# Small inputs on a second queue, more input buffers, and a new order for the first six tiles of a fused convolution block

## The diff under test

The vectors and the Toeplitz matrix are loaded by ScalarE's queue. The other loads of the start get a new order on SyncE; x gets 4 slots for 3, and the transposed tiles get 3 for 2. The work on tiles 0 to 5 and on the weight products stands in a new order in the lists of TensorE, ScalarE and VectorE. The loops over the later tiles are as before.

```diff
@@ -43,7 +43,7 @@
 assert all(t // 2 == unit[0] // 2 for unit in UNITS for t in unit)
 assert [t for unit in UNITS for t in unit] == list(range(TILES))
 
-X_SLOTS, XW_SLOTS, RES_SLOTS = 3, 2, 5
+X_SLOTS, XW_SLOTS, RES_SLOTS = 4, 3, 5
 TAPS = [(0, -1), (0, 1), (-1, -1), (-1, 0), (-1, 1), (1, -1), (1, 0), (1, 1)]
 CONV_STEPS = KC * len(TAPS)
 PASSES = [(0, 0), (1, 0), (0, 1)]
@@ -253,12 +253,6 @@
                 wait_for(sp, out_added, o, KC, stop)
                 sp.dma_start(rows_of(out, o)[:, slice(first, stop)], xres_sb[:, o % 2, slice(first, stop), 0:npx(o)]) \
                     .then_inc(out_stored[o % 2], 16)
-            def load_vec():
-                sp.dma_start(vecs[:, :], vec).then_inc(vecs_loaded, 16)
-
-            def load_toep():
-                sp.dma_start(toep_sb[:, :, :], toep).then_inc(toep_loaded, 16)
-
             def load_pi():
                 sp.dma_start(r_pi[:, :, :].rearrange("p k n -> p (k n)"), raw_pi).then_inc(pi_loaded, 16)
 
@@ -269,27 +263,25 @@
                 sp.dma_start(raw2[:, :], raw_w2).then_inc(raw2_loaded, 16)
 
             load_xw(0)
-            load_vec()
+            load_xw(1)
+            load_x(0)
+            load_x(1)
+            load_raw1()
             load_pi()
-            load_toep()
-            load_x(0)
-            load_xw(1)
-            load_x(1)
+            load_xw(2)
+            load_raw2()
             load_x(2)
-            load_xw(2)
+            load_x(3)
+            load_x(4)
             load_xw(3)
-            load_raw1()
-            load_x(3)
-            load_raw2()
+            load_xw(4)
+            load_x(5)
+            load_xw(5)
+            load_xw(6)
             load_xres(0)
             load_xres(1)
-            load_xw(4)
-            load_xw(5)
-            load_x(4)
-            load_x(5)
             load_x(6)
             load_x(7)
-            load_xw(6)
             load_xw(7)
             for n in range(5, TILES + LAST_LAG):
                 if n > 5:
@@ -453,29 +445,29 @@
                 mm(t1_ps[0][:, 0:256], zeros[:, 0:128], zeros[:, 0:256], start=True, stop=True)
             z_stage(0)
             z_stage(1)
+            make_w1(0)
             t1_stage(0)
-            z_stage(2)
             t1_stage(1)
-            make_w1(0)
             make_w1(1)
-            make_b1()
             make_p(0)
             make_p(1)
+            z_stage(2)
+            make_b1()
+            make_w2(0)
             z_stage(3)
-            make_w2(0)
+            t1_stage(2)
+            z_stage(4)
+            w1_stage(0, 0, KE)
             make_w2(1)
-            z_stage(4, 0, 1)
-            t1_stage(2)
-            z_stage(4, 1, 2)
-            w1_stage(0, 0, KE)
+            z_stage(5)
+            make_b_out()
             t1_stage(3)
-            make_b_out()
-            z_stage(5)
+            w1_stage(1, 0, 1)
             post_stage(0)
             w2_stage(0)
-            w1_stage(1, 0, KE)
+            w1_stage(1, 1, KE)
+            t1_stage(4)
             post_stage(1)
-            t1_stage(4)
             w2_stage(1)
             for n in range(6, TILES + LAST_LAG):
                 t, s, u = n, n - 1, n - FF_LAG
@@ -576,37 +568,45 @@
                 act.wait_ge(w2_made, b + 1)
                 activation(flat(w2_hl[0])[:, b * 512:(b + 1) * 512], out_ps2[:, b, :], ACT.Copy) \
                     .then_inc(w2_copied, 1)
+            def load_vec():
+                act.dma_start(vecs[:, :], vec).then_inc(vecs_loaded, 16)
+
+            def load_toep():
+                act.dma_start(toep_sb[:, :, :], toep).then_inc(toep_loaded, 16)
+
+            load_vec()
+            load_toep()
             bn_root()
             affine(0)
             res_high(0)
             affine(1)
             res_high(1)
+            copy_w1(0)
             take_t1(0)
             take_t1(1)
             affine(2)
-            affine(3)
-            copy_w1(0)
+            copy_post()
             copy_w1(1)
-            gelu1(0)
             copy_p()
             res_high(2)
+            gelu1(0)
+            copy_w2(0)
+            affine(3)
+            take_t1(2)
+            affine(4)
             res_high(3)
-            copy_post()
-            copy_w2(0)
-            copy_w2(1)
-            affine(4)
-            take_t1(2)
             gelu2(0, 0)
             gelu2(0, 1)
+            res_high(4)
+            copy_w2(1)
+            affine(5)
+            gelu1(1)
             take_t1(3)
-            gelu1(1)
-            res_high(4)
-            affine(5)
-            affine(6)
-            res_high(5)
             gelu2(1, 0)
             gelu2(1, 1)
+            res_high(5)
             take_t1(4)
+            affine(6)
             gelu1(2)
             for n in range(6, TILES + LAST_LAG):
                 t, s, g, u = n, n - 1, n - FF_LAG + 1, n - FF_LAG
@@ -755,44 +755,41 @@
 
             dve.wait_ge(vecs_loaded, 16)
             bn_program()
-            split_pi()
             res2(0)
             res_low(0)
             res2(1)
+            split_pi()
+            split_w1(0)
             res_low(1)
-            taps(0, 0, 7)
+            taps(0, 0, 8)
+            taps(1, 0, 1)
             res2(2)
-            taps(0, 7, 8)
-            taps(1, 0, 2)
+            taps(1, 1, 2)
+            split_w1(1)
+            split_post()
+            res_low(2)
             split_g1(0)
-            split_w1(0)
+            res2(3)
+            taps(1, 2, 4)
             take_b1()
-            split_w1(1)
-            res2(3)
-            taps(1, 2, 3)
-            res_low(2)
+            taps(1, 4, 6)
+            res2(4)
+            taps(1, 6, 8)
+            split_w2(0)
             res_low(3)
-            taps(1, 3, 5)
-            split_w2(0)
-            split_post()
-            taps(1, 5, 7)
+            res_low(4)
+            split_g2(0, 0)
+            res2(5)
             split_w2(1)
-            taps(1, 7, 8)
-            res2(4)
-            split_g2(0, 0)
+            split_g1(1)
+            take_b_out()
             split_g2(0, 1)
-            taps(2, 0, 1)
-            take_b_out()
-            taps(2, 1, 2)
-            split_g1(1)
-            res_low(4)
-            res2(5)
+            taps(2, 0, 4)
             add_out(0)
-            taps(2, 2, 4)
-            res_low(5)
             split_g2(1, 0)
             taps(2, 4, 5)
             split_g2(1, 1)
+            res_low(5)
             taps(2, 5, 8)
             for n in range(6, TILES + LAST_LAG):
                 t, u, o = n, n - FF_LAG, n - LAST_LAG
```

## The computation

```python
h = (x - bn_mean) * (bn_gamma * rsqrt(bn_var + eps)) + bn_beta
h = irfft2(rfft2(h, norm='ortho') * (alpha_real + 1j * alpha_imag), norm='ortho')
res2 = h
t = conv1x1(h, pi_w, pi_b)
y = gelu(dwconv3(t, dw_w, dw_b))
y = conv1x1(y, fpw_w, fpw_b)
y = gelu(conv1x1(y, ffn1_w, ffn1_b))      # 256 -> 512 channels
y = conv1x1(y, ffn2_w, ffn2_b)            # 512 -> 256
h = conv1x1(y, po_w, po_b) + res2
out = conv1x1(h, post_w, post_b) + x
```

## Baseline

| | |
|---|---|
| measured, median of 3 | 271.26 us |
| the profiled execution's own time | 271.24 us |
| its span on the slowest core (core 1) | 269.5 us |
| spans of cores 0 to 7 | 263.0, 269.5, 268.5, 262.7, 264.6, 266.2, 264.0, 268.9 us |
| mean granted TensorE clock of cores 0 to 7 | 0.994, 0.981, 0.981, 0.994, 0.987, 0.987, 0.987, 0.981 |
| core 1, busy: TensorE, VectorE, ScalarE | 257.9 (96%), 225.8 (84%), 161.2 us (60%) |
| core 1, HBM read and written | 21.90 MB, 6.55 MB |

### Profiler output for the unedited kernel

The page is one execution under the profiler, slowest core; times in us unless marked ns, Lnnn a source line. Parts: engine busy times, 40 slices in busy tenths (PEclk is TensorE's granted clock), DMA queues, the critical chain, the costliest instruction groups (busy, mean ns, idle before and its releaser), DMA issues.

```text
span 269.5 us, 3511 instructions; the slowest of 8 cores (262.7 to 269.5 us)
## 1 busy us (share of the span) xinstructions
PE 257.9 (96%) x1310; PEld 226.3 (84%) x1310; DVE 225.8 (84%) x282; ACT 161.2 (60%) x234; POOL 1.5 (1%) x7
## 2 busy tenths in 40 slices
PE   8698699999999999999999999999999999999995
PEld 6594588998888888888888889888888888888895
DVE  2569769999979999789997899998899957889732
ACT  4365557978347748558385693756937377363550
POOL 2000000000000000000000000000000000000000
PEclk9769899999999999999999999999999999999999
DMA  6959935009207217154062450521204022040311
GB/s 129 267 137 267 253 105 200 4 7 259 77 0 219 73 33 210 53 156 139 5 213 73 102 194 2 170 73 73 73 2 147 0 75 73 0 146 2 122 74 49
DMA packets 13979, 28.67 MB, mean 106 GB/s; under 512 B 1107, under 2 KB 11979, under 8 KB 13835
## 3 DMA queue, kind: packets, MB, share of 16 engines
q1 hardware_dynamic: 13963, 28.45, 36.6%
HBM read 21.90 MB, written 6.55 MB: 106 GB/s over the span
## 4 chain that ended last, share of the span: by engine, by line
PE 85%; DMA 11%; ACT 2%; SPq 1%; issue 1%; DVE 0%
PE out_ps L318 39%; PE f_ps L318 25%; PE t_ps L318 10%; PE z_ps L338 8%; DMA raw<-in_raw_w 5%; DMA xw_sb<-in_xw 3%; DMA x_sb<-in_x 2%; PE f_ps L435 1%; PE out_ps L395 1%; ACT x_sb L507 1%; ACT acc_sb L531 1%; SPq L238 0%; ACT t_sb L529 0%; SPq L244 0%; DVE xres_sb L748 0%
## 5 line engine op out<-in xcount | busy, mean ns | idle before, releaser
L723 DVE SCALAR_TENSOR_TENSOR acc_sb<-t_sb,vecs,acc_sb 128x960 f32<-128x960 f32 (+2 forms) x144 | 129.3, 955 | 0.7 <-ACT t_sb L529 0.5
L557 ACT ACTIVATE g_sb<-f_ps,b 128x480 f32<-128x480 f32 (+1 forms) x56 | 35.7, 640 | 37.5 <-PE f_ps L318 37.3
L318 PE MATMUL f_ps<-g_h,w_h 128*128 128x480 f32 (+1 forms) x112 | 42.2, 377 | 1.4 <-issue 0.9
L318 PE MATMUL f_ps<-g_h,w_l 128*128 128x480 f32 (+1 forms) x112 | 41.4, 370 | 0.0
L318 PE MATMUL out_ps<-g_l,w_h 128*128 128x480 f32 (+1 forms) x112 | 41.4, 369 | 0.0
L318 PE MATMUL out_ps<-g_h,w_l 128*128 128x480 f32 (+1 forms) x112 | 41.3, 369 | 0.0
L318 PE MATMUL f_ps<-g_l,w_h 128*128 128x480 f32 (+1 forms) x112 | 41.3, 369 | 0.0
L318 PE MATMUL out_ps<-g_h,w_h 128*128 128x480 f32 (+1 forms) x112 | 41.1, 367 | 0.0
L737 DVE TENSOR_TENSOR g_l<-g_sb,g_h 128x960 fp32r<-128x960 f32 (+1 forms) x28 | 30.9, 1108 | 10.6 <-ACT g_h L561 10.6
L338 PEld LDWEIGHTS z_ps<-toep_sb,xw_sb 120*128 120x128 f32 (+1 forms) x224 | 28.7, 202 | 3.8 <-DMA xw_sb<-in_xw 2.8
L338 PE MATMUL z_ps<-toep_sb,xw_sb 120*128 120x120 f32 (+1 forms) x224 | 29.2, 286 | 2.6 <-DMA xw_sb<-in_xw 2.6
(11 more groups left out here) (67 smaller groups left out, 344.7 us busy)
## 6 DMA issues: line engine op xcount, KB each, us to landing
xw_sb<-in_xw SPq DMA_DIRECT2D x12, 480.0 KB, 5.2
x_sb<-in_x SPq DMA_DIRECT2D x12, 480.0 KB, 5.4
xres_sb<-in_x SPq DMA_DIRECT2D x12, 480.0 KB, 3.6
out<-xres_sb SPq DMA_DIRECT2D x12, 480.0 KB, 4.0
raw<-in_raw_w SPq DMA_DIRECT2D x1, 1024.0 KB, 14.4
g_sb<-in_raw_w SPq DMA_DIRECT2D x1, 768.0 KB, 7.8
xw_sb<-in_xw SPq DMA_DIRECT2D x2, 320.0 KB, 3.8
x_sb<-in_x SPq DMA_DIRECT2D x2, 320.0 KB, 5.9
```

Of the source, the lines that this page charges most:

```text
L318: ins = mm(dst, stat[i][a], mov[i][b], start=(first and i == 0 and p == 0), stop=(last and i == n - 1 and p == len(PASSES) - 1))
L557: activation(g2_sb[:, c, 0:npx(t)], f1_ps[c % 2][:, 0:npx(t)], ACT.Gelu, bias=b1[:, c:c + 1]).then_inc(gelu2_done, 1)
L723: stt(a, t1_rows(tiles, k, dh, dw), tap_w(dh, dw, k), a, ALU.mult, ALU.add) \
```

## Expected

TensorE was taken to bound the kernel; raw2's 2.2 us and most of the second transposed tile's 2.6 us go, raw1's 1.2 us stay: 4 to 5 us off core 1, so 266.5 us, 8 in 10 between 262.5 and 270.7.

## Timing with the edit

New time over old: 0.9929, so faster.

The changed kernel takes 269.52 us (median of 6 runs, 269.23 to 270.01) against 271.38 us before (6 runs beside it): a ratio of 0.9929, 95% interval 0.9908 to 0.9949. Ten further runs of it, beside 19 others of the kernel before, gave 0.9959 (0.9934 to 0.9984). So the change is worth 0.4 to 0.7%, some 1 to 2 us, where 4.8 were forecast.

What follows compares the result with a forecast made beforehand.

Steps and rivals of the forecast that it cites:

- Only the start can give time: Start of the kernel, core 1: TensorE hardly stops later; its waits for transfers at the start come to 6.0 us.
- Raw2, moved up, costs TensorE no wait: Start: raw2, moved from thirteenth load to eighth, lands at about 20 us, so TensorE's 2.2 us wait goes.
- The second transposed tile's 2.6 us mostly go: Start: the second transposed tile now loads second, so most of TensorE's 2.6 us wait for it goes.
- The 1.2 us for raw1 stay, and no more: Start: raw1's product now comes before tile 0's first convolution and may wait as long as before, 1.2 us.
- TensorE bounds the kernel, and more than 4 to 5 us is unlikely, as VectorE is then the limit: Whole kernel: TensorE busy 257.9 of 269.5 us on core 1; VectorE, full from 24 to 55 us on core 3, caps the gain.
- The way to a slower kernel: the taps begin later and VectorE can't make it up: Tiles 0 to 2: raw1 lands late, TensorE waits for VectorE at a lower clock, some 274 us; slower had chance 0.14.
- Core 3 as the measure of a start without waits: Core 3's span of 262.7 us: its 6.8 us difference from core 1 is about what the early transfers cost.
- The later slots are worth nothing: Beyond the start: the slots free buffers that TensorE wasn't waiting for, so they give no time.

## Looking back

### Why the gain was less than half of the forecast

The cause of the measured outcome: the change took the wait for raw2 out of the first tiles, and paid for most of it by starting VectorE's taps 3 us later. In the changed kernel VectorE has hardly any idle time from its first tap to the output bias, 31 us later (0.4 us on the slowest core), so each microsecond that the first tap is late arrives at the end: on its eight cores the span is the begin of the first tap plus 245.1 to 245.6 us. With the way to the first tap put back as it was before (pi second in the loads and split at once, the first weight product behind the first convolution), and all the rest as changed, the kernel took 266.28 us, a ratio of 0.9831 (0.9788 to 0.9875) to the kernel before, against 269.43 us and 0.9959 for the changed kernel on the same chip.

Point by point:

- *Only the start can give time.* Right. From the output bias to the `z_stage` of tile 6 it is 23.9 us before and 23.8 after, and the 191 us behind that differ by 0.3 us.
- *Raw2, moved up, costs TensorE no wait.* Right on all eight cores; it landed at 20.3 to 21.9 us, for the 20 forecast, and was first used at 26.7 us on the slowest core. The forecast counted 2.2 us; with TensorE's low clock behind the wait and VectorE's gaps it was worth more: on the three slowest cores VectorE's way from the first tap to the output bias fell from 35.1 to 35.9 us to 31.2 us or less. Moving only the raw weights up, in the kernel before, gave 0.9946 (0.9914 to 0.9977), about as much as the whole change; raw1 moved with raw2 in that run too, so the share of raw2 alone isn't known.
- *The second transposed tile's 2.6 us mostly go.* That wait went, but it brought nothing on the slowest core: tile 1's product with the Toeplitz matrix then waited for VectorE's sum of tile 0 (0.9 us) and tile 0's for that matrix to land (0.8 us there, up to 2.0 on others). It began at 11.24 us, where on the slowest core before it began at 11.91, and the 0.7 us so won went in the next wait, for raw1.
- *The 1.2 us for raw1 stay, and no more.* This is the step that failed. The forecast priced the first weight product ahead of tile 0's convolution only by TensorE's wait for raw1, and that wait was indeed at most 1.4 us on any core. It left out what stands behind that wait: the product's own run, 3.78 us at the low clock on the slowest core (1.98 us on the core whose clock was full by then), and tile 0's convolution only after it, on which the first tap waits. So the first tap moved from 17.98 to 21.07 us in the mean of the cores: a term of 3.1 us, sized at nothing. Two more items stood close behind. Pi was now loaded behind raw1, and its low part was ready only at 17.9 us on the slowest core; with the product put behind the convolution again and pi left there, TensorE waited 2.2 to 4.5 us for pi, and the kernel took 270.3 us. And VectorE now split the product's low part ahead of tile 1's residual part: on the slowest core it still had 0.28 us to spare before the tap, on six others the tap came straight behind these two.
- *TensorE bounds the kernel, and more than 4 to 5 us is unlikely, as VectorE is then the limit.* TensorE is busy 96% of the span, but from the first tap to the output bias VectorE is the limit, and the forecast had that in hand: it used this to cap the gain at 4 to 5 us and didn't ask when VectorE would start. With half of the later weight products left out, TensorE had 4.6 us less to do beside VectorE's full 31 us, and the time was 269.70 us, not less than the 269.43 of the changed kernel.
- *The way to a slower kernel: the taps begin later and VectorE can't make it up.* The first half of it happened: the taps began later on all eight cores. But TensorE did not then wait at a lower clock (from 24 us on the granted clock was 0.99 to 1.00 on every core), and 274 us did not come: for that the first tap would have had to come some 4.5 us later still (an estimate: 274 less the measured 269.5, as a late first tap arrives whole at the end). It made the fastest core slower (262.7 to 265.3 us), which the time of the slowest core doesn't show.
- *Core 3 as the measure of a start without waits.* Wrong as used: its 262.7 us held an early first tap (16.6 us) as well as almost no gap behind it. Of the 6.8 us between it and core 1, 2.1 lay ahead of the first tap and 4.7 behind it, and the change took the first part away.
- *The later slots are worth nothing.* This wasn't tried by itself.

The low clock at the start is part of this sum. On the slowest core of the changed kernel the granted clock was 0.71 of 2.4 GHz from 7.4 to 15.4 us and 0.68 from 15.4 to 24, after TensorE had waited 0.75, 0.93 and 0.66 us in turn, so that part of the time ran at the 1.2 GHz level. TensorE's timeline there shows four matmuls of one form, one half of the first weight product and then the other, at either level:

```profile
15.64 3.78 PE L410 MATMUL out_ps<-g_sb 128*128 128x512 f32 x4 [0.66 <-DMA g_sb<-in_raw_w]
...
25.00 1.88 PE L410 MATMUL out_ps<-g_sb 128*128 128x512 f32 x4
```

That the throttled clock is the default and activity releases it is what the Trainium skill says ("TensorE: Matmul & The Clock Gate", Part 1: The HAM clock gate). This trace agrees in the two levels and their order, 3.78 and then 1.88 us; which of them is the default no run here shows. On the slowest cores the change moved the low clock from raw2's first product to the first weight product, which now stands in front of the taps: raw2's took 3.54 us before (core 1) and 1.89 us after (core 2), and the first weight product's four matmuls 3.78 us after, where before (core 1) eight such matmuls took 3.70.

### What to carry to other kernels

When two engines are both nearly full, ask of a reorder not only which waits it removes but when it lets the fuller engine begin: put ahead of that engine's first item only what this item needs. Two traces with marks on the fuller engine's list (its first item, the last one before the steady loop) show in two numbers whether a gain was given back. A load that waits for a free slot holds up every load behind it on the same list; moving only the two weight loads across it gave here about as much as the whole change (a ratio of 0.9946, 0.9914 to 0.9977).

### What the runs showed of the hardware

The second queue did not make the small load land sooner. From ScalarE's queue the 112.5 KB Toeplitz matrix took 6.8 to 7.6 us from issue to landing on the eight cores, beside SyncE's large loads; from SyncE's list it took 3.3 to 5.0 us as third load, and 4.0 to 5.9 us as fourth in the kernel before. This agrees with the Trainium skill ("DMA: Bandwidth & Descriptors", Issuing engines are not separate DMA queues), by which transfers issued from different engines run on the same 16 DMA engines and interleave. Yet with the small loads on SyncE the kernel took 270.4 us, not less: tile 1's product with that matrix still waited 2.0 to 3.6 us for VectorE's sum of tile 0, and the first tap came at 21.4 us in the mean of the cores, for 21.1. Whether the second queue is a gain of up to 1 us or none is left open, as the two ran on different chips.
